# Dummy matmuls in portions, a halved first cut, and shorter quantisation factors in an AdaLN and FFN kernel

**Profiler page.** One profiled execution on the slowest core, in us unless ns is written; L12 is line 12 of the kernel. 1 busy time (PEld: TensorE's weight loads), 2 busy tenths in 40 slices (PEclk: granted clock), 3 DMA queues, 4 the chain that ended last, 5 costly groups with the idle time before them and its releaser, 6 DMA issues.

```text
span 353.6 us, 3024 instructions
## 1 busy us (share of the span) xinstructions
PE 312.2 (88%) x896; PEld 159.1 (45%) x896; DVE 260.1 (74%) x323; ACT 187.9 (53%) x183; POOL 111.6 (32%) x68
## 2 busy tenths in 40 slices
PE   7899987999999999999999999800078999999996
PEld 6456666444445444444444444300063444444445
DVE  2967998999966667399999989989889733455111
ACT  1168865232323243279999968898947321233300
POOL 0587750069200000033364039998740000000000
PEclk9999999999999999999999999965557999999999
DMA  8999500000000000003426000084530212333311
GB/s 254 367 381 377 198 3 0 0 0 0 0 0 0 2 0 0 0 23 156 178 89 268 0 2 0 0 356 179 178 119 2 70 64 104 119 119 119 119 61 59
DMA packets 12733, 35.05 MB, mean 99 GB/s; under 512 B 1176, under 2 KB 7088, under 8 KB 11952
## 3 DMA queue, kind: packets, MB, share of 16 engines
q1 hardware_dynamic: 11792, 33.58, 25.6%
q10 hardware_dynamic: 928, 1.31, 1.1%
HBM read 24.40 MB, written 10.49 MB: 99 GB/s over the span
## 4 chain that ended last, share of the span: by engine, by line
PE 70%; DVE 12%; POOL 7%; ACT 5%; issue 3%; DMA 2%; ACTq 0%; POOLq 0%; DVEq 0%
PE ps L1013 41%; PE ps L1060 21%; POOL gbuf L390 6%; PE ps L1077 3%; DVE gint L847 3%; DVE wuT L847 3%; ACT gbuf L445 2%; PE ps L921 2%; DMA ubuf<-in_L_ffn_w_gate 2%; DVE gbuf L663 1%; PE ps L932 1%; ACT ps L570 1%; DVE gbuf L691 1%; POOL ubuf L351 1%; PE ps L979 1%
## 5 line engine op out<-in xcount | busy, mean ns | idle before, releaser
L1013 PE MATMUL ps<-ubuf,gbuf 128*128 128x512 f32 (+1 forms) x192 | 83.1, 593 | 0.7 <-DVE ubuf L731 0.7
L1013 PE MATMUL ps<-ubuf,wuT 128*128 (+1 forms) x192 | 83.2, 593 | 0.0
L1060 PE MATMUL ps<-ubuf,wdT 128*128 128x512 f32 x168 | 74.0, 603 | 1.0 <-ACT ubuf L583 1.0
L488 ACT ACTIVATE gbuf<-ps 128x1024 f32 (+1 forms) x24 | 24.6, 1024 | 61.1 <-PE ps L1013 61.1
L1013 PEld LDWEIGHTS ps<-ubuf,wuT 128*128 128x128 f32 x192 | 36.2, 190 | 45.3 <-issue 45.3
L1013 PEld LDWEIGHTS ps<-ubuf,gbuf 128*128 128x128 f32 x192 | 36.1, 190 | 44.9 <-issue 44.4
L1060 PEld LDWEIGHTS ps<-ubuf,wdT 128*128 128x128 f32 x168 | 32.5, 194 | 41.9 <-issue 41.4
L605 DVE TENSOR_REDUCE mx<-gbuf (+1 forms) x24 | 28.7, 1215 | 20.4 <-ACT gbuf L488 20.4
L900 PE MATMUL ps<-ident 128*128 128x128 f32 x92 | 16.8, 354 | 29.4 <-DVE mx L847 26.8
L869 DVE SCALAR_TENSOR_TENSOR gbuf<-ps,sc,gbuf 128x1024 f32<-128x1024 f32 x7 | 9.0, 1283 | 38.8 <-PE ps L1060 38.8
L605 DVE TENSOR_REDUCE mx<-ubuf 128x1 f32<-128x1024 f32 (+1 forms) x31 | 35.0, 1177 | 0.4 <-ACT ubuf L511 0.3
(11 more groups left out here) (101 smaller groups left out, 401.6 us busy)
## 6 DMA issues: line engine op xcount, KB each, us to landing
up_spill<-ubuf SPq DMA_DIRECT2D x4, 1536.0 KB, 5.0
gbuf<-in_x SPq DMA_DIRECT2D x8, 512.0 KB, 8.2
gbuf<-in_x_turned SPq DMA_DIRECT2D x8, 512.0 KB, 3.7
ubuf<-in_x_turned SPq DMA_DIRECT2D x7, 512.0 KB, 8.7
out<-gbuf SPq DMA_DIRECT2D x7, 512.0 KB, 2.9
ubuf<-up_spill SPq DMA_DIRECT2D x2, 1536.0 KB, 7.9
gbuf<-up_spill SPq DMA_DIRECT2D x4, 768.0 KB, 5.0
gbuf<-in_L_cond_down_w SPq DMA_DIRECT2D x8, 128.0 KB, 7.5
```

Source lines behind the costliest of these rows:

```text
L488: act.activation(gbuf[:, bass.ds(TI + TI * t + 2 * S * q, 2 * S)], ps[:, 2 * q:2 * q + 2, :], ACT.Copy).then_inc(pair_sb, 1)
L1013: ins = pe.matmul(ps[:, j, :], wT[:, I * c + P * j:I * c + P * (j + 1)], ubuf[:, bass.ds(TE * position + S * c, S)], start=c == 0, stop=c ...
L1060: ins = pe.matmul(ps[:, 2 * s + c, :], wdT[:, H * j + P * c:H * j + P * (c + 1)], oq32[s][:, S * j:S * (j + 1)], start=j == 0, stop=j == I ...
```

**Old kernel.**

| | before |
|---|---|
| time, median of 3 runs | 357.23 us (357.0 to 357.48) |
| profiled execution | 355.42 us, span 353.6 us |
| mean granted clock | 0.947 |
| TensorE busy | 312.2 us (88%) |
| VectorE busy | 260.1 us (74%) |
| ScalarE, GpSimd busy | 187.9 us (53%), 111.6 us (32%) |
| end of the last up product on TensorE | 229.8 us |
| 11th, 13th, 16th product of the search ended at | 253.76, 257.52, 262.89 us |
| last spread of a maximum (L999) began at | 263.16 us |

**Computes.**

```python
def act_qdq(x):
    qmax = 2.0 ** 15 - 1.0
    scale = jnp.maximum(jnp.max(jnp.abs(x)) / qmax, 1e-12)
    return jnp.clip(jnp.round(x / scale), -qmax - 1.0, qmax) * scale

def _L0_ffn_ref(x, w_gate, w_up, w_down):
    x = act_qdq(x)
    up = act_qdq(x @ lpbq_dequant(w_up).T)
    gate = act_qdq(x @ lpbq_dequant(w_gate).T)
    sig = fixed_qdq_u16(jax.nn.sigmoid(gate))
    gate = act_qdq(gate * sig)
    o = act_qdq(gate * up)
    return o @ lpbq_dequant(w_down).T

x = x + _L0_ffn_ref(_L0_cond_ref(x, ...), w_gate, w_up, w_down)
```

**Modification.** Where nine dummies stood behind the 13th product of the search and four behind the last spread, there are now 8, 8, 7 and 7 dummies behind the 11th, 13th, 14th and 15th product, then the spread, then 7. The first cut of tile 0 of the down stage (512 columns) becomes two of 256. Of the three small instructions between a global maximum and the rounding factor two are left: 1/unit * 1e-12 is worked out earlier (`unit_step`), and the step that is only needed later is worked out behind the factor (`scale_value`).

```diff
--- before.py
+++ after.py
@@ -52,13 +52,14 @@
 
 
     WARM_Z = 2
-    WARM = (10, 8, 8, 5, 9, 4)
-    WARM_AT = 2 * T - 3
+    WARM = (10, 8, 8, 5, 7)
+    WARM_PACED = ((2 * T - 5, 8), (2 * T - 3, 8), (2 * T - 2, 7), (2 * T - 1, 7))
 
     STAT_PARTS = [(t, t, 0, Q) for t in range(T - 1)] + [(T - 1, T - 1, 0, Q // 2), (T - 1, T, Q // 2, Q)]
     HS = S // 2
     LAST_PIECES = ((2, 0, S), (3, S, S // 2), (4, S + S // 2, S // 2))
-    FIRST_CUTS, CUTS = IC, IC // 2
+    FIRST = [(0, S // 2), (S // 2, S)] + [(S * j, S * (j + 1)) for j in range(1, IC)]
+    FIRST_CUTS, CUTS = len(FIRST), IC // 2
     assert S == 512 and Q == 4 and K == P and IC % 2 == 0 and T % 4 == 0
 
     x_t = x.rearrange("t (p q) h -> t p (q h)", q=Q)
@@ -247,9 +248,9 @@
             return CUTS * t + n + 1 + (FIRST_CUTS - CUTS)
 
         def cut_of(n, cuts):
-            return TI // cuts * n, TI // cuts * (n + 1)
-
-        S_C, INV_C, S_G, K_G, S_U, K_U, S_H, K_H, S_HU, S_O, K_O, S_GS, NS_G, NK_G, TMP, TOPV, STEP_C, STEP_GS, STEP_HU = range(19)
+            return FIRST[n] if cuts == FIRST_CUTS else (TI // cuts * n, TI // cuts * (n + 1))
+
+        S_C, INV_C, S_G, K_G, S_U, K_U, S_H, K_H, S_HU, S_O, K_O, S_GS, NS_G, NK_G, TMP, TOPV, STEP_C, STEP_GS, STEP_HU, TINY_C, TINY_GS, TINY_HU = range(22)
 
         def col(k):
             return sc[:, k:k + 1]
@@ -613,20 +614,24 @@
                 dve.wait_ge(max_bc, rounds[0])
                 small(dve.reduce_max(col(TOPV), ps[:, 7, 0:P], AX.X))
 
-            def unit_step(unit, step):
-
-                dve.tensor_scalar(col(step), col(unit), 1.0 / A_QMAX, None, ALU.mult).then_inc(calc, 1)
-                count[0] += 1
-
-            def scale_factor(unit, step, s_, k_, last=None):
-
-                small(dve.tensor_scalar(col(s_), col(TOPV), col(step), TINY, ALU.mult, ALU.max))
-                small(dve.reciprocal(col(TMP), col(s_)))
-                ins = dve.tensor_scalar(col(k_), col(TMP), col(unit), None, ALU.mult)
+            def unit_step(unit, step, tiny):
+
+                small(dve.reciprocal(col(tiny), col(unit)))
+                dve.tensor_scalar(col(step), col(unit), 1.0 / A_QMAX, None, ALU.mult)
+                small(dve.tensor_scalar(col(tiny), col(tiny), TINY, None, ALU.mult))
+
+            def scale_factor(tiny, k_, last=None):
+
+                small(dve.tensor_scalar(col(TMP), col(TOPV), 1.0 / A_QMAX, col(tiny), ALU.mult, ALU.max))
+                ins = dve.reciprocal(col(k_), col(TMP))
                 if last is None:
                     small(ins)
                 else:
                     ins.then_inc(last, 1)
+
+            def scale_value(step, s_):
+
+                small(dve.tensor_scalar(col(s_), col(TOPV), col(step), TINY, ALU.mult, ALU.max))
 
             dve.wait_ge(const_ok, 4)
             dve.wait_ge(ids_in, 16)
@@ -734,7 +739,7 @@
                 dve.tensor_scalar(ct, ct, col(INV_C), INT_ROUND, ALU.mult, ALU.add).then_inc(cround, 1)
                 dve.wait_ge(cround, t)
                 dve.tensor_scalar(ct, ct, INT_ROUND, None, ALU.subtract).then_inc(cq_ok, 1)
-            unit_step(S_C, STEP_C)
+            unit_step(S_C, STEP_C, TINY_C)
             for m in (1, 2):
                 weight_scales(m)
 
@@ -753,7 +758,8 @@
             take_gmax(T - 1)
             dve.wait_ge(gmax_ok, NPAIR * T)
             global_max(mx[:, 0:NPAIR * T])
-            scale_factor(S_C, STEP_C, S_G, K_G, kg_ok)
+            scale_factor(TINY_C, K_G, kg_ok)
+            scale_value(STEP_C, S_G)
             dve.wait_ge(kg_ok, 1)
             dve.wait_ge(kg_ok, 1)
             dve.tensor_scalar(col(NK_G), col(K_G), -1.0, None, ALU.mult).then_inc(neg_ok, 1)
@@ -807,10 +813,11 @@
                     small(dve.scalar_tensor_tensor(mx2[:, NPART:NPART + 1], top[:, 0:1].bitcast(I32), -1.0, topi[:, :],
                                                    ALU.mult, ALU.mult))
                     small(dve.tensor_scalar(col(S_GS), col(S_G), 1.0 / SIG_STEPS, None, ALU.mult))
-                    unit_step(S_GS, STEP_GS)
+                    unit_step(S_GS, STEP_GS, TINY_GS)
             dve.wait_ge(h_ok, NPART)
             global_max(mx2[:, 0:NPART + 1])
-            scale_factor(S_GS, STEP_GS, S_H, K_H, kh_ok)
+            scale_factor(TINY_GS, K_H, kh_ok)
+            scale_value(STEP_GS, S_H)
             for pair in range(taken, NPAIR * T):
                 take_umax(pair)
                 for t, after in HABS_AFTER_UMAX.items():
@@ -820,11 +827,12 @@
                                           ALU.max, apply_absolute_value=True).then_inc(habs2_ok, 1)
             dve.wait_ge(umax_ok, NPAIR * T + 1)
             global_max(mx[:, 0:NPAIR * T + 1])
-            scale_factor(S_C, STEP_C, S_U, K_U, ku_ok)
+            scale_factor(TINY_C, K_U, ku_ok)
+            scale_value(STEP_C, S_U)
             dve.wait_ge(kh_ok, 1)
             dve.wait_ge(ku_ok, 1)
             small(dve.tensor_scalar(col(S_HU), col(S_H), col(S_U), None, ALU.mult))
-            unit_step(S_HU, STEP_HU)
+            unit_step(S_HU, STEP_HU, TINY_HU)
 
 
             lo = TI // 4 * len(LAST_HABS_AFTER)
@@ -849,7 +857,7 @@
                                          accum_out=mx2[:, n:n + 1]).then_inc(omax_ok, 1)
             dve.wait_ge(omax_ok, 2 * T)
             global_max(mx2[:, 0:2 * T])
-            scale_factor(S_HU, STEP_HU, S_O, K_O)
+            scale_factor(TINY_HU, K_O)
 
 
             def round_product(t, s, cuts=CUTS):
@@ -872,6 +880,7 @@
             dve.wait_ge(hq_ok, 2)
             dve.wait_ge(uq_ok, ends[1])
             round_product(0, 0, FIRST_CUTS)
+            scale_value(STEP_HU, S_O)
             round_product(1, 1)
             dve.wait_ge(hq_ok, T)
             for s in range(2):
@@ -1046,19 +1055,22 @@
             for n in range(at_h + 1, KEEP):
                 project(wuT, n, T + KEEP + n, last=n == KEEP - 1)
             spread_max()
-            pe.wait_ge(omax_ok, WARM_AT)
+            for products, n in WARM_PACED:
+                pe.wait_ge(omax_ok, products)
+                keep_clock(n)
+            spread_max()
             keep_clock(WARM[4])
-            spread_max()
-            keep_clock(WARM[5])
 
 
             def project_out(t, s, cuts=CUTS):
                 for n in range(cuts):
+                    lo, hi = cut_of(n, cuts)
                     pe.wait_ge(oq32_ok, rounded(t, n) - (0 if cuts == CUTS else FIRST_CUTS - CUTS))
-                    for j in range(IC // cuts * n, IC // cuts * (n + 1)):
+                    for j in range(lo // S, -(-hi // S)):
+                        a, b = max(lo - S * j, 0), min(hi - S * j, S)
                         for c in range(HC):
-                            ins = pe.matmul(ps[:, 2 * s + c, :], wdT[:, H * j + P * c:H * j + P * (c + 1)],
-                                            oq32[s][:, S * j:S * (j + 1)], start=j == 0, stop=j == IC - 1)
+                            ins = pe.matmul(ps[:, 2 * s + c, a:b], wdT[:, H * j + P * c:H * j + P * (c + 1)],
+                                            oq32[s][:, S * j + a:S * j + b], start=j == a == 0, stop=j == IC - 1)
                 ins.then_inc(o_ps, 1)
 
             pe.wait_ge(pair_sb, 3 + 2 * T * NPAIR)
```

**Estimate beforehand.** TensorE was taken as the bound except for a gap of about 27 us behind VectorE's product search. Terms 1.65 + 0.5 + 0.5 - 0.5 = 2.15, taken as 2.3 us, gave 354.9 us, range 353.8 to 356.6.

**Outcome.** The edit saved 1.0% of the run time.

The change makes the kernel faster. In the first comparison the medians were 353.19 us (352.42 to 354.16, 4 runs) against 357.12 us (355.52 to 357.48, 4 runs): 3.9 us less, ratio 0.990 with a 95% interval of 0.9858 to 0.9942. The forecast had been 2.3 us less.

The account below looks back on a forecast made before the run.

Parts of the forecast that it names:

- The clock in the down stage: First down products: 3.3 us at half speed hold work of 1.65 us at full clock, so 1.65 us saved.
- The last factor and the factor in front of GpSimd's roundings: One of three small instructions goes behind the last maximum and ahead of GpSimd's eight roundings: 0.25 us saved at each.
- The added reciprocals: They fall where VectorE waits; no cost was put in the sum.
- The halved cut: First cut of the down stage: a half costs VectorE and ScalarE about 0.4 us each, not 0.68 and 0.65; 0.5 us less.
- The queue of thirty dummies in front of the last spread: Dummies queue before the last spread, ending near 263.7 us instead of before 262.9; 0.5 us taken off the gain.
- the 4 to 6 us of the forecast: After some 4 to 6 us of new dummies at 0.47 us each the clock is back; the rest cost 0.23 us each.
- The strongest way to a slower kernel: Small dummies don't bring the clock back, the spread comes 4.7 us late, time about 361.5 us; slower given 0.08.
- too short a stretch: The old nine dummies, 4.21 us from 257.57, don't bring the clock back; first down products start at half speed.

Follow-up runs that it names:

- second comparison: The changed kernel once more, with no edit, against the kernel before, beside the follow-up experiments: 352.22 us (5 runs) against 355.45 us (20 runs), ratio 0.9921.

**Why the prediction was right about the way and short in the size.**

The main cause of the gain is TensorE's clock: it is back at full speed before the last spread, where it used to come back 3.3 us into the down stage. All nine runs of the changed kernel had a mean granted clock of 0.961 or more, 19 of the 20 runs of the kernel before 0.952 or less. With the new dummies alone the kernel gained 1.86 us of the 3.06 us by the profiles (1.8 us by the times), 1.6 us of it in the down stage and the rest in the spread, the one matmul that hands the last maximum to all partitions. The smaller factors and the halved cut bring the first down product forward by another 1.15 us, and with the clock back in time all of that reaches the end. With the old dummies in place they gave 0.73 us by the one profile and 1.6 us by the median of ten runs that scatter over 4 us, so that their size by themselves is less certain than that of the clock.

Point by point:

- The clock in the down stage, forecast at 1.65 us: right. The stage from its first product to the end fell from 86.97 to 85.39 us, 1.58 us.
- The last factor and the factor in front of GpSimd's roundings, forecast at 0.5 us together: right. The latter went from 1.09 to 0.84 us between reduction and first rounding.
- The added reciprocals, forecast to fall where VectorE waits: right. Behind the factor for u VectorE still waited 0.45 us for GpSimd (0.69 us before).
- The halved cut, forecast at 0.5 us: right. From VectorE's first cut to the first product it took 1.62 us before and 1.14 us with the halves, 0.48 us less.
- The queue of thirty dummies in front of the last spread, forecast to cost 0.5 us: this is the step that failed. In the changed kernel it cost nothing: the clock was back after 3.2 us, and the dummies ran out 0.05 us before the maximum was made. With the new dummies alone the clock came back after 5.3 us, inside the 4 to 6 us of the forecast, and the dummies ended at 263.57 us, near its 263.7. But the spread could not have begun before 263.2 us anyway, since VectorE reduces the maxima first; the forecast had counted from 262.9 us, the end of the last product. The cost was 0.07 us. The forecast's own figures would have said so: with the clock back after 5 us, ten to eleven dummies at 0.47 us and the rest at 0.23 us end at 263.2 us, where the spread of the kernel before began (263.16 us); 263.7 us belongs to a clock that is back after 6 us.
- The spread itself, left out of the sum: with the clock back it takes 0.31 us less (1.06 to 0.75 us from the start of the maximum to the next reduction). The forecast let the full clock act on the down products alone, but the spread's matmul is the first thing behind the dummies and lies on the path.
- The factor for the gate, left out of the sum: TensorE's wait for a bank fell from 0.84 to 0.58 us. The forecast named two places where the smaller factor counts, and there were three. Up to the last maximum the two first factors gave 0.45 us, where 0.25 us had been counted.

So the sum had to be 3.1 us and not 2.15 or 2.3 us. By that, 357.23 - 3.1 = 354.1 us would have been forecast. The rest, to the 353.19 us measured, no trace accounts for; it is put down to scatter, because in the second comparison, with more runs, the medians differ by 3.2 us and not 3.9 us. There the kernel before had a median of 355.45 us, 1.8 us below the one that the forecast started from. The kernel before ran from 353.36 us, at a mean granted clock of 0.961, to 358.5 us, at 0.937, in 20 runs; no trace of those two runs is shown, so that where they kept or lost the clock is left open. A profile of the changed kernel lost it for 3.4 us in the adapter stage and came 1.9 us later to the gate product than its repeat. A range of 2.8 us around one median was too narrow for that.

The strongest way to a slower kernel, that small dummies don't bring the clock back, did not come about: in all four profiles with thirty dummies they did. A milder form of it can be had. With the same thirty dummies begun two products later, the spread stood in the queue until the result came 2.5 us later, and only 0.5 us of the gain was left in the one profile.

The forecast called the old nine dummies too short a stretch to bring the clock back. They were, with 4.21 us, in two profiles; but the length alone does not decide it. The traces showed the clock back 3.2 us (twice), 2.9 us and 5.3 us after the first dummy of a nearly unbroken stretch, with some 13 to 23 instructions done by then (16 took 3.56 us), so that 2.9 us was enough in one profile where 4.21 us was not in two others. The 4 to 6 us of the forecast were met in one profile of four; that both profiles of the changed kernel had 3.2 us, and so an empty queue, may in part be luck. On this the Trainium skill, "TensorE: Matmul & The Clock Gate", in its Part 1 on the clock gate, says that warming up is a budget of time and not a number of matmuls, and that it varies from run to run. The traces agree with the second half. On the first they can't decide, since the dummies followed one another at the same distance in all of them.

**What to carry to other kernels.**

When TensorE has idled and its clock has fallen, look at which level the first work behind the gap runs, and at what it costs: here 1.6 us of matmuls and 0.3 us of a one-matmul broadcast on the critical path. Dummies must begin early enough that the clock is back and the queue is empty when the real work arrives. Portions tied to the progress of the busy engine stretch them up to that moment when the clock comes back early, as it did in the changed kernel, where the last portion stood waiting for its product; in one block they would have ended at about 264 us and left TensorE idle for half a microsecond (an estimate from 16 instructions in 3.56 us and 14 in 1.73 us; no run left the portions out). They don't shorten the queue when the clock comes back late: with the new dummies alone TensorE never waited for a portion behind the second, and the queue ended 0.4 us after the maximum. Count a smaller factor at every place where an engine waits for it, and compare profiles from a common event, since the scatter of the start (1.9 us) was more than half of the effect.

**What the runs showed of the hardware.**

- The granted clock was 0.50 throughout a stretch of 4.21 us of dummies, a gap of 1.4 us and a second stretch of about 2.5 us; it rose only in the down stage. In another profile it was 1.00 after 2.9 us of the same dummies.
- A dummy matmul of 128 columns in f32 shows as two instructions. One of them cost 0.22 to 0.23 us at half clock (16 in 3.56 us, 18 in 4.21 us) and 0.12 us at full clock (14 in 1.73 us).
- An earlier start at half clock wasn't worth its length in the one profile of it: the first product came 1.15 us earlier and the end 0.73 us, as the clock came back 4.1 us after the first product instead of 3.3 us.
- A gap of 2.5 us of TensorE in the adapter stage was followed in one profile by 3.4 us at half clock; in the repeat of the same kernel, where the idle times at that place were 0.3 us, the stage ran at full clock.
